# Moving the hi/lo split of the experts' weights three quarters of a step earlier in an eight-core decoder kernel

### What is the reference?

```python
x = x + _L0_attn_ref(_layernorm(x), ...)
x = x + _L0_xattn_ref(_layernorm(x), ctx_1024, ctx_1024, ...)   # 16 heads of 64, causal, 77 keys
x = x + _L0_ffn_ref(_layernorm(x), router_w, w_gate, w_up, w_down)
...
# _L0_ffn_ref
multiplier, selected = sparsemixer_eval(x @ router_w.T, JITTER_EPS)
for e in range(8):
    h = silu(x @ w_gate[e].T) * (x @ w_up[e].T)
    out = out + dense_w[:, e:e + 1] * (h @ w_down[e].T)
```

### Which lines change?

The four pieces are issued at the end of quarters 1, 2 and 3 of step 6 and quarter 0 of step 7, in place of the four quarters of step 7, on ScalarE and GpSimd alike. The buffers of the split weights are reserved one step longer, from step 6 on.

```diff
@@ ExpertMixture.__init__
-        self.w_hi = [sb(what + "_hi", [C, E * F_TILES, 128], F32R, at - 1, at + 4) for what in ("gate", "up")]
-        self.w_lo = [sb(what + "_lo", [C, E * F_TILES, 128], F32R, at - 1, at + 4) for what in ("gate", "up")]
+        self.w_hi = [sb(what + "_hi", [C, E * F_TILES, 128], F32R, at - 2, at + 4) for what in ("gate", "up")]
+        self.w_lo = [sb(what + "_lo", [C, E * F_TILES, 128], F32R, at - 2, at + 4) for what in ("gate", "up")]
@@ decoder_program, gpsimd
-                    if step == 7:
-                        moe.split_gpsimd(pool, r)
+                    if (step, r) in ((6, 1), (6, 2), (6, 3), (7, 0)):
+                        moe.split_gpsimd(pool, (r + 3) % 4)
@@ decoder_program, scalar
-                    if step == 7:
-                        moe.split_scalar(act, r)
+                    if (step, r) in ((6, 1), (6, 2), (6, 3), (7, 0)):
+                        moe.split_scalar(act, (r + 3) % 4)
```

### Where does the old version spend its time?

The page is one execution under the profiler, slowest core; times in us unless marked ns, Lnnn a source line. Parts: engine busy times, 40 slices in busy tenths (PEclk is TensorE's granted clock), DMA queues, the critical chain, the costliest instruction groups (busy, mean ns, idle before and its releaser), DMA issues.

```text
span 438.7 us, 8832 instructions; the slowest of 8 cores (429.5 to 438.7 us)
## 1 busy us (share of the span) xinstructions
PE 376.9 (86%) x3329; PEld 305.7 (70%) x3329; DVE 317.4 (72%) x744; ACT 225.5 (51%) x377; POOL 198.2 (45%) x242
## 2 busy tenths in 40 slices
PE   2758886989999998979999997985998899978784
PEld 1335575668898986869999997863676677655464
DVE  2589837858786877875567675378999988872885
ACT  3359652463643565362222223225998888965431
POOL 3176895312311655230234422156667755743442
PEclk9969966999999999999898898897999999998999
DMA  5600000000370000040048730000000000000001
GB/s 106 200 0 2 2 1 0 1 8 1 114 184 1 0 2 2 1 64 2 17 90 97 87 86 0 1 1 0 9 9 2 9 10 1 1 2 0 1 12 39
DMA packets 13206, 12.83 MB, mean 29 GB/s; under 512 B 4219, under 2 KB 11563, under 8 KB 12780
## 3 DMA queue, kind: packets, MB, share of 16 engines
q1 hardware_dynamic: 13164, 12.26, 13.6%
HBM read 9.64 MB, written 2.62 MB: 28 GB/s over the span
## 4 chain that ended last, share of the span: by engine, by line
PE 60%; DVE 20%; issue 9%; ACT 5%; POOL 3%; DMA 2%; SPq 1%; POOLq 0%; DVEq 0%; ACTq 0%
PE banks L1365 7%; PE banks L425 7%; PE banks L414 4%; PE banks L1350 4%; PE banks L1351 4%; PE banks L1352 4%; PE banks L1043 3%; PE banks L441 3%; PE banks L1079 3%; PE banks L1054 3%; DVE narrow_b_row_max L560 2%; PE banks L1068 2%; DVE narrow_a_scores L554 2%; DVE narrow_b_scores L554 2%; PE banks L1021 2%
## 5 line engine op out<-in xcount | busy, mean ns | idle before, releaser
L348 POOL TENSOR_TENSOR narrow_b_scores<-narrow_b_scores,narrow_b_row_max 128x1024 f32<-128x1024 f32 (+1 forms) x32 | 49.7, 1563 | 18.2 <-DVE narrow_b_row_max L560 18.2
L1410 ACT ACTIVATE moe_gate<-banks 128x512 f32<-128x512 f32 x32 | 19.1, 597 | 67.2 <-PE banks L1352 67.2
L969 POOL TENSOR_TENSOR cross_probs<-cross_exps,cross_inv_sums 128x616 f32<-128x616 f32 x16 | 19.5, 1219 | 61.0 <-DVE cross_inv_sums L1236 61.0
L1476 DVE TENSOR_TENSOR moe_hidden<-moe_gate,banks 128x512 f32<-128x512 f32 x32 | 22.0, 687 | 28.6 <-ACT moe_gate L1410 28.4
L425 PE MATMUL banks<-ident,narrow_b_scores 128*128 128x128 f32 (+1 forms) x256 | 36.4, 288 | 5.3 <-ACT narrow_b_scores L478 4.2
L425 PEld LDWEIGHTS banks<-ident,narrow_b_scores 128*128 128x128 f32 (+1 forms) x256 | 29.4, 150 | 15.6 <-ACT narrow_b_scores L478 8.1
L484 ACT COPY narrow_b_probsT<-banks 128x1024 f32<-128x1024 f32 (+1 forms) x32 | 32.4, 1012 | 11.8 <-PE banks L425 11.5
L1365 PE MATMUL banks<-moe_wd,moe_hidden 128*128 128x128 f32 x256 | 37.8, 296 | 0.6 <-DVE moe_hidden L1476 0.5
L348 POOL TENSOR_TENSOR narrow_a_scores<-narrow_a_scores,narrow_a_row_max 128x1024 f32<-128x1024 f32 x16 | 30.7, 1928 | 15.7 <-DVE narrow_a_row_max L560 15.7
L1365 PEld LDWEIGHTS banks<-moe_wd,moe_hidden 128*128 128x128 f32 x256 | 34.8, 211 | 1.2 <-DVE moe_hidden L1476 0.7
L478 ACT ACTIVATE narrow_b_scores<-narrow_b_scores 128x1024 f32<-128x1024 f32 (+1 forms) x32 | 28.7, 898 | 6.9 <-POOL narrow_b_scores L348 6.8
(11 more groups left out here) (277 smaller groups left out, 1129.7 us busy)
## 6 DMA issues: line engine op xcount, KB each, us to landing
bias_lines<-self_line SPq DMA_DIRECT2D x1, 2048.0 KB, 23.8
moe_gate_raw<-in_moe_gate SPq DMA_DIRECT2D x1, 1024.0 KB, 5.9
moe_up_raw<-in_moe_up SPq DMA_DIRECT2D x1, 1024.0 KB, 10.5
moe_wd<-in_moe_down SPq DMA_DIRECT2D x1, 1024.0 KB, 13.7
self_bias<-bias_lines SPq DMA_DIRECT2D x1, 1024.0 KB, 5.6
x_all<-in_x SPq DMA_DIRECT2D x4, 128.0 KB, 5.9
self_w<-in_self_w SPq DMA_DIRECT2D x2, 256.0 KB, 2.8
cross_w_raw<-in_cross_wq SPq DMA_DIRECT2D x1, 512.0 KB, 7.7
```

Of the source, the lines that this page charges most:

```text
L348: pool.tensor_tensor(scores, scores, self.buf.row_max[:, chunk, :].unsqueeze(2).to_broadcast([TOK, 8, self.KL]), ALU.subtract).then_inc(se ...
L969: pool.tensor_tensor(self.probs[:, r % 2, :, :], self.exps[:, r % 2, :, :], self.inv_sums[:, r % 2, :].unsqueeze(2).to_broadcast([TOK, 8, ...
L1410: act.activation(self.gate[:, e % 2, :, :], self.bank_gate[e % 2].rearrange("p (f t) -> p f t", f=self.F_TILES), ACT.Silu).then_inc(self.g ...
L1476: dve.tensor_tensor(self.hidden[:, e % 2, :, :], self.gate[:, e % 2, :, :], self.bank_up[e % 2].rearrange("p (f t) -> p f t", f=self.F_TILES),
```

### What were the times without the change?

| | us |
|---|---|
| time before, median of 3 runs (lowest to highest) | 435.76 (435.51 to 437.57) |
| profiled execution, its own time | 440.46 |
| its span on the slowest core | 438.7 |
| PE busy in the span | 376.9 (86%) |
| DVE busy | 317.4 (72%) |
| ACT busy | 225.5 (51%) |
| POOL busy | 198.2 (45%) |

### What was predicted before the run?

TensorE was taken to bound the last two steps of the wide attention. Removing its 1.73 us wait from 435.76 us gave 434.0 us; the prediction was 434.1 us, between 432.7 and 435.9 us.

### What happened to the run time?

The edit saved 0.65% of the run time.

The changed kernel is a little faster: ratio to the kernel before 0.9935, 95% interval 0.9916 to 0.9953, which is 2.8 us (2.1 to 3.7).

A forecast was written before the change was run, and what follows sets the result against it.

The forecast's parts named there:

- The sum: Whole kernel: 435.76 us less TensorE's 1.73 us wait at the start of step 8, giving 434.0 us.
- their slack: Start of step 7: xnT_hi put off by a 1.06 us cast, needed some 6 us later; probabilities about 1 us late.
- the term that missed: Start of step 8: TensorE's wait for the experts' normalised tokens goes and everything behind follows, 1.73 us.

### Why the prediction had the cause right and the size too small

The main cause: in the kernel before, GpSimd's fourth subtraction (2.35 us) was running when VectorE had to normalise the experts' first tokens. The second of the two instructions of that normalisation took 2.46 us instead of 0.34 us, TensorE waited 1.73 us for it, and on seven of eight cores it then ran at the lower clock (granted 0.50), so that the out projection behind took 3.3 to 3.6 us instead of 1.95 us. The change takes the subtraction away from there, and step 8 becomes 22.64 us long, from 24.58 us or 26.1 to 26.4 us.

- **What holds VectorE up.** The forecast read the late normalisation as held back by the subtraction, since both ended together (174.31 and 174.24 us). Right, and shown: with only the fourth piece left at its old place the kernel took 0.9989 of the time before (0.9965 to 1.0013), and the normalisation 2.71 us again. With the subtraction left in its place on GpSimd but freed from waiting for its cast, so that it was over just as the normalisation began, step 8 took 22.64 us and the kernel 0.9944 (0.9903 to 0.9984). The Trainium skill, SBUF — State Buffer, section "SBUF: two separate sides", describes this as an exclusive lock on a port pair that VectorE and GpSimd share, held for a whole instruction, needed by VectorE in a two-port mode or, beside a GpSimd instruction that reads SBUF, with two SBUF inputs. The trace agrees: the normalisation (2.71 for 0.59 us) and the small subtraction ctxT_lo with two SBUF inputs (1.85 for 0.31 us) ended just behind GpSimd's subtraction beside them, while operations that read PSUM kept their length beside it (0.86 us).
- **What the normalisation takes.** The forecast gave it 1.08 us once it is free, the time of the like one a step earlier. It takes 0.59 us. The one a step earlier ran at 143.07 to 144.15 us, beside GpSimd's probabilities (142.60 to 143.82 us), and so looks held up itself. The sum did not use this time.
- **What cancels.** The forecast said that ctxT_lo, a small subtraction on VectorE in the wide attention, would be held up one step sooner and that this comes to nothing. Right: step 6 +0.49 us, step 7 -0.50 us. TensorE waits 0.25 to 0.26 us for the VectorE operation behind ctxT_lo, in step 7 before and in step 6 after. With all pieces moved by a single quarter the cost stayed in step 7 and the kernel took 0.9930 (0.9892 to 0.9967) of the time before.
- **What the start of step 7 bears.** The forecast said that the third piece, its cast now ahead of ScalarE's xnT_hi and its subtraction ahead of GpSimd's probabilities, would stay inside their slack. Right: VectorE waited 0.43 us for xnT_hi and the probabilities came at 150.74 instead of 149.53 us, yet step 7 takes 25.02 us, 0.50 us less than before.
- **The size: 1.73 us was the wait, not the cost.** This is the term that missed. The forecast of 434.1 us meant 0.9962 of the time before; 0.9935 was measured, with an interval that ends at 0.9953. A gain of over 0.5%, which the measured 0.65% is, had been given a chance of 0.27. That the median after, 434.11 us, meets the forecast almost to the digit is luck: the median before, over 20 runs too, was 436.59 us, not the 435.76 us of three runs that the sum began with. Two parts were left out. The wait alone is worth 1.94 us and not 1.73 us (step 8 on the core that kept its clock), most of the rest because transposes that need not wait start 0.17 us before the modelled end of the matmuls ahead of them. And on seven of eight cores the idle time was followed by the lower clock, worth another 1.55 to 1.80 us. That this follows from the idle time is shown: with the idle time filled by matmuls of no use, and the normalisation as late as before, step 8 took 24.6 us on all eight cores and the kernel 0.9949 of the time before (0.9899 to 0.9999). The forecast looked at the one core where the clock had stayed up in that step, because it was the slowest, and so saw none of this; what made that core the slowest lay elsewhere, as its steps 9 to 12 took 97.50 us in that execution and those of cores 0 to 3 took 92.1 us.
- **What the sum comes to.** A core gains 1.94 us, or 3.5 to 3.7 us where the clock had fallen; the measured 2.8 us (2.1 to 3.7) of the slowest core lies between. Averaged over all cores and the executions that the ratios count, the span of a core fell from 432.0 us before (23 executions) to 428.3 us with the change (19) and to 428.8 us with every piece moved by one quarter (10). These 3.2 to 3.7 us suggest that in the other executions too the clock falls on most cores, but this is an estimate: how often it falls there was not measured.

### What carries over to other kernels?

Look for a VectorE instruction that takes several times its usual length and ends together with one of GpSimd: here, moving GpSimd's instruction by one slot, or letting it start sooner, was enough, and moving it further bought nothing. Price a TensorE wait with what follows it, too: read the granted clock just behind the wait, on all cores and not only on the slowest, since the same idle time cost one core 1.9 us here and its neighbour 3.6 us. When a change moves a collision instead of removing it, compare the lengths of single steps: those of steps 6 and 7 agreed across the eight cores of a kernel to some 0.04 us here, so that shifts of 0.5 us stood out, while the whole time showed nothing of them.

### What did the runs show of the hardware?

An idle time of TensorE of 1.72 to 1.73 us, behind 46 us at granted clock 1.00 on all eight cores (120 to 166 us), was followed by the lower clock on seven of eight cores before and on five of eight with only the fourth piece left behind; without it, on all eight cores of four kernels (the changed one, all pieces moved by one quarter, the last subtraction freed from its cast, and the idle time filled), the granted clock stayed at 1.00 from 166 to 184 us. What sets apart the four cores that waited and kept their clock stays open; no run tried it.
